# First stage of a vision tower: values move to the keys' PSUM banks, and VectorE's query-key product moves to the end

**Profile.** How to read it: one execution, slowest core, us unless ns; L and a number is a source line. 1 busy time by engine, 2 the same in 40 slices (tenths; PEclk the granted TensorE clock), 3 DMA queues, 4 the chain that set the end, 5 groups by cost and what they waited for, 6 DMA issues and landing times. The chain is left out here.

```text
span 3308.8 us, 84550 instructions
## 1 busy us (share of the span) xinstructions
PE 3017.7 (91%) x32742; PEld 2307.4 (70%) x32827; DVE 2365.4 (71%) x5616; ACT 1632.1 (49%) x3331; POOL 1909.7 (58%) x2093
## 2 busy tenths in 40 slices
PE   6998889479999999999999947799999899999998
PEld 6787778358887888888888722476666666666665
DVE  5788788568888888888888747786333367777775
ACT  4666666326665666666666635434444322222221
POOL 2555555326666666666666634546677256666666
PEclk9999999759999999999999969899999999999999
DMA  5665666455666556665566436323675344787432
GB/s 162 185 207 184 199 194 207 132 118 149 168 163 161 153 145 167 165 167 152 149 163 164 122 118 203 110 64 84 167 175 168 95 85 71 109 116 109 74 55 39
DMA packets 594619, 464.66 MB, mean 140 GB/s; under 512 B 289385, under 2 KB 571549, under 8 KB 593780
## 3 DMA queue, kind: packets, MB, share of 16 engines
q1 hardware_dynamic: 549528, 430.82, 49.9%
q0 software_dynamic: 44736, 29.00, 5.2%
HBM read 230.00 MB, written 212.77 MB: 134 GB/s over the span
## 5 line engine op out<-in xcount | busy, mean ns | idle before, releaser
L2014 POOL DMA_INDIRECT out<-ex_y,ex_rows x248 | 412.6, 1664 | 302.7 <-DVE ex_y L2117 240.5
L872 DVE TENSOR_REDUCE p_mx<-p_psS 98x2 f32<-98x390 f32 (+1 forms) x1024 | 527.4, 557 | 0.0
L818 ACT ACTIVATE p_after<-p_psF 98x392 f32<-98x392 f32 x512 | 254.9, 498 | 479.1 <-PE p_psF L964 479.0
L821 ACT ACTIVATE p_probs<-p_psE 98x392 f32<-98x392 f32 x1024 | 449.0, 495 | 0.0
L866 DVE COPY_PREDICATED p_psS<-p_later,p_psD 98x196 f32<-98x196 uint32 x1024 | 330.6, 362 | 116.0 <-PE p_psS L950 107.5
L767 POOL TENSOR_SCALAR_AFFINE_SELECT p_after<-p_after 98x392 f32<-98x392 f32 x512 | 273.6, 534 | 238.9 <-ACT p_after L818 238.8
L771 POOL TENSOR_SCALAR_AFFINE_SELECT p_probs<-p_probs 98x392 f32<-98x392 f32 x512 | 273.8, 535 | 85.5 <-ACT p_probs L821 79.8
L987 PE MATMUL p_psO<-p_probs,p_v 98*32 98x196 f32 x4096 | 279.4, 345 | 2.1 <-POOL p_probs L771 2.1
L1531 ACT ACTIVATE sh_g<-sh_psG,sh_first_b 128x512 f32<-128x512 f32 (+1 forms) x200 | 135.7, 679 | 286.3 <-PE sh_psG L104 275.4
L1507 POOL DMA_INDIRECT scratch_xe<-sh_xs,sh_sidx x196 | 202.3, 1032 | 74.4 <-issue 55.0
L104 PE MATMUL sh_psG<-sh_xT,sh_first_w1h 128*128 128x512 bf16 (+1 forms) x776 | 231.3, 379 | 13.1 <-DMA sh_blk<-in_blk 11.5
(11 more groups left out here) (293 smaller groups left out, 9309.0 us busy)
## 6 DMA issues: line engine op xcount, KB each, us to landing
scratch_stack<-p_st SPq DMA_DIRECT2D x64, 784.0 KB
p_L<-scratch_stack SPq DMA_DIRECT2D x192, 196.0 KB, 4.3
p_U<-scratch_stack SPq DMA_DIRECT2D x192, 196.0 KB, 4.5
scratch_xe<-p_zero SPq DMA_DIRECT2D x32, 1152.0 KB, 6.0
p_x<-in_x SPq DMA_DIRECT2D x16, 1344.0 KB, 10.7
p_x<-in_x SPq DMA_DIRECT2D x16, 1008.0 KB, 8.9
p_K<-scratch_stack SPq DMA_DIRECT2D x64, 196.0 KB, 4.0
p_vraw<-scratch_v SPq DMA_DIRECT2D x32, 392.0 KB
```

Source lines behind the costliest of these rows:

```text
L818: act.activation(after[c][:].rearrange("p h t -> p (h t)"), psF[:, 0:4 * TILE], ACT.Exp, scale=DK ** -0.5).then_inc(p_ok.sem, 1)
L821: act.activation(probs[c][:, b, :], psE[:, b, 0:PAIR], ACT.Exp, scale=DK ** -0.5).then_inc(p_ok.sem, 1)
L872: nc.vector.tensor_reduce(mx[g1][:, c, 4 * q1 + 2 * b:4 * q1 + 2 * b + 2], own, AX.X, ALU.max).then_inc(s_max.sem, 1)
L2014: nc.gpsimd.indirect_dma_start(out=d["out"], out_offset=bass.IndirectOffsetOnAxis(ap=rows[w][0:height, at:at + 1], axis=0), in_=y[u][0:hei ...
```

**Old kernel.**

| what | value |
|---|---|
| time, median of 3 runs (lowest to highest) | 3303.82 us (3302.6 to 3304.65) |
| time of the profiled execution | 3310.55 us, its span 3308.8 us |
| granted TensorE clock, mean of the span | 0.952 |
| busy in the span: PE / DVE / ACT / POOL | 91% / 71% / 49% / 58% |
| busy from 300 to 400 us: PE / DVE / ACT / POOL | 90% / 81% / 61% / 55% |
| granted TensorE clock from 300 to 400 us | 0.91 |

**Computes.**

```python
out = jnp.einsum('bnp,dp->bnd', patches, W) + b                 # h, the embedding
x = _layernorm(h)
Q = (x @ Wq).reshape(B, S, H, dk).transpose(0, 2, 1, 3)
K = (x @ Wk).reshape(B, S, H, dk).transpose(0, 2, 1, 3)
V = (x @ Wv).reshape(B, S, H, dv).transpose(0, 2, 1, 3)
term1 = jnp.einsum('bhqd,bhkd->bhqk', Q, K)
term2 = jnp.einsum('bhqd,kd->bhqk', Q, r)                       # r: sines and cosines of the position
term3 = jnp.einsum('hd,bhkd->bhk', u, K)[:, :, None, :]
term4 = jnp.einsum('hd,kd->hk', v, r)[None, :, None, :]
scores = (term1 + term3 + _rel_shift(term2 + term4)) / jnp.sqrt(dk)
```

**Patch.** The values go to `psJ[0]`, the tile of the keys, and are formed before the codes. The queries follow the codes, in `psJ[1]`, which they now have to themselves; the keys come last and wait until ScalarE has evicted the values. ScalarE copies the keys to `k32` after both halves of the queries instead of before them. In VectorE's `rotate` the product of queries and shifted keys moves from the first place to the last, and with it the wait for `k32` and the signal that the queries have been read; the memset of the product's last columns comes right behind it. The signal `prods` falls away.

```diff
@@ -184,7 +184,7 @@
         kh_ok, kl_ok = signal("kh"), signal("kl")
         k32_ok, qh_ok, q_used = signal("k32"), signal("qh", 2), signal("q_read_by_dve", 2)
         ab_ok, abh_ok, abl_ok = signal("ab", 2), signal("ab_hi", 2), signal("ab_lo", 2)
-        prods, prod_ok = signal("prods_written"), signal("prod")
+        prod_ok = signal("prod")
         c_ok, c32_ok = signal("c_in_psum"), signal("c32")
         v_ok = signal("v32")
         h0_out, st_out = transfers("h0_stored"), transfers("stack_stored", 2)
@@ -292,7 +292,7 @@
                     if known(n, 0, PAIRS):
                         act.wait_ge(t_ok.sem, t_ok.at(n))
 
-                        act.wait_ge(jq_ok.sem, jq_ok.at(n - 1))
+                        act.wait_ge(jk_ok.sem, jk_ok.at(n - 1))
                         act.wait_ge(nl_ok.sem, nl_ok.at(n - 1))
                         act.activation(nh[:, :, new[u]], psT[:, :, 0:tokens(u)], ACT.Copy).then_inc(nh_ok.sem, 1)
                     if known(n, 0, PAIRS - 2):
@@ -307,14 +307,10 @@
                         act.wait_ge(jv_ok.sem, jv_ok.at(n))
                         act.wait_ge(v_out.sems[u], v_out.at(n - 2, u))
                         act.activation(v32[u][:].rearrange("p t c -> p (t c)"),
-                                       psJ[1][0:WIDE].rearrange("p b c -> p (b c)")[:, 0:C * count(u)], ACT.Copy).then_inc(v_ok.sem, 1)
+                                       psJ[0][0:WIDE].rearrange("p b c -> p (b c)")[:, 0:C * count(u)], ACT.Copy).then_inc(v_ok.sem, 1)
                     if known(n, 0, PAIRS - 1):
                         normalise(n + 1, 1 - u)
                     if known(n, 0, PAIRS):
-                        act.wait_ge(jk_ok.sem, jk_ok.at(n))
-                        act.wait_ge(prod_ok.sem, prod_ok.at(n - 1))
-                        act.wait_ge(kl_ok.sem, kl_ok.at(n - 1))
-                        act.activation(k32[:, :, 0:PAIR], psJ[0][:, :, 0:PAIR], ACT.Copy).then_inc(k32_ok.sem, 1)
                         act.wait_ge(st_out.sems[u], st_out.at(n - 2, u))
                         for m in range(2):
                             act.wait_ge(jq_ok.sem, jq_ok.at(n, m + 1))
@@ -323,6 +319,10 @@
                             act.wait_ge(rt_ok.sem, rt_ok.at(n - 1, m + 1))
                             act.activation(qsw[0:64, m, :], psJ[1][64:128, m, 0:PAIR], ACT.Copy)
                             act.activation(qsw[64:128, m, :], psJ[1][0:64, m, 0:PAIR], ACT.Copy).then_inc(qsw_ok.sem, 1)
+                        act.wait_ge(jk_ok.sem, jk_ok.at(n))
+                        act.wait_ge(prod_ok.sem, prod_ok.at(n - 1))
+                        act.wait_ge(kl_ok.sem, kl_ok.at(n - 1))
+                        act.activation(k32[:, :, 0:PAIR], psJ[0][:, :, 0:PAIR], ACT.Copy).then_inc(k32_ok.sem, 1)
                         act.wait_ge(k32_ok.sem, k32_ok.at(n))
                         act.activation(st[u][:, :, KH, :], k32[:, :, 0:PAIR], ACT.Copy).then_inc(kh_ok.sem, 1)
 
@@ -342,7 +342,7 @@
 
             @block.vector
             def _(dve):
-                for s in (xl_ok, h0_ok, stats_ok, mv_ok, recip_ok, rstd_ok, nl_ok, q_used, rt_ok, prods, prod_ok, c32_ok):
+                for s in (xl_ok, h0_ok, stats_ok, mv_ok, recip_ok, rstd_ok, nl_ok, q_used, rt_ok, prod_ok, c32_ok):
                     s.open(dve)
                 nc.vector.memset(eps[:], EPS)
                 nc.vector.memset(k32[:], 0.0)
@@ -377,7 +377,6 @@
 
                 def position(n, u):
                     if known(n, 1, PAIRS + 1):
-                        dve.wait_ge(k32_ok.sem, k32_ok.at(n - 1))
                         dve.wait_ge(abl_ok.sem, abl_ok.at(n - 2))
                         dve.wait_ge(st_out.sems[1 - u], st_out.at(n - 3, 1 - u))
                         rotate(n - 1, 1 - u, 0)
@@ -404,19 +403,19 @@
                         return nc.vector.scalar_tensor_tensor(rt[:, m, r, :], q, cols[:, m, col:col + 1], rot[:, r, :],
                                                               ALU.add, ALU.mult)
 
-                    last = nc.vector.scalar_tensor_tensor(prod[:, m, :], q, cols[:, m, 0:1], k32[:, m, 1:PAIR + 1],
-                                                          ALU.add, ALU.mult)
-                    if m:
-                        last.then_inc(prods.sem, 1)
                     term(0, q, 1)
                     term(2, q, 1)
-                    if m:
-                        dve.wait_ge(prods.sem, prods.at(n))
-                        nc.vector.memset(prod[:, :, S - 1:PAIR:S], NEVER / DK).then_inc(prod_ok.sem, 1)
                     nc.vector.scalar_tensor_tensor(st[u][:, m, QL, :], q, cols[:, m, 0:1], st[u][:, m, QH, :],
-                                                   ALU.add, ALU.subtract).then_inc(q_used.sem, 1)
+                                                   ALU.add, ALU.subtract)
                     term(1, swapped, 2)
                     term(3, swapped, 2).then_inc(rt_ok.sem, 1)
+                    if m == 0:
+                        dve.wait_ge(k32_ok.sem, k32_ok.at(n))
+                    nc.vector.scalar_tensor_tensor(prod[:, m, :], q, cols[:, m, 0:1], k32[:, m, 1:PAIR + 1],
+                                                   ALU.add, ALU.mult).then_inc(q_used.sem, 1)
+                    if m:
+                        dve.wait_ge(q_used.sem, q_used.at(n))
+                        nc.vector.memset(prod[:, :, S - 1:PAIR:S], NEVER / DK).then_inc(prod_ok.sem, 1)
 
                 dve.wait_ge(w_hi, 1)
                 nc.vector.tensor_tensor(wl[:], w32[:], wh[:], ALU.subtract).then_inc(w_lo, 1)
@@ -487,6 +486,12 @@
                         embed(n + 1, 1 - u)
                     if known(n, 0, PAIRS):
                         pe.wait_ge(nl_ok.sem, nl_ok.at(n))
+                        pe.wait_ge(k32_ok.sem, k32_ok.at(n - 1))
+                        for t in range(count(u)):
+                            cut = slice(new[u].start + t * WIDE, new[u].start + (t + 1) * WIDE)
+                            last = three_products(nc, psJ[0][0:WIDE, t // 2, (t % 2) * C:(t % 2 + 1) * C], [
+                                (nh[:, c, cut], nl[:, c, cut], gh[:, c, 3 * C:], gl[:, c, 3 * C:]) for c in range(2)])
+                        last.then_inc(jv_ok.sem, 1)
                     if known(n, 1, PAIRS + 1):
                         pe.wait_ge(prod_ok.sem, prod_ok.at(n - 1))
                         for t in range(4):
@@ -498,18 +503,12 @@
                     if known(n, 0, PAIRS):
                         pe.wait_ge(q_used.sem, q_used.at(n - 1))
                         pe.wait_ge(qsw_ok.sem, qsw_ok.at(n - 1))
-                        for t in range(count(u)):
-                            cut = slice(new[u].start + t * WIDE, new[u].start + (t + 1) * WIDE)
-                            last = three_products(nc, psJ[1][0:WIDE, t // 2, (t % 2) * C:(t % 2 + 1) * C], [
-                                (nh[:, c, cut], nl[:, c, cut], gh[:, c, 3 * C:], gl[:, c, 3 * C:]) for c in range(2)])
-                        last.then_inc(jv_ok.sem, 1)
-                        pe.wait_ge(k32_ok.sem, k32_ok.at(n - 1))
+                        for m in range(2):
+                            rows(psJ[1][:, m, 0:PAIR], 128 * m, u).then_inc(jq_ok.sem, 1)
+                        pe.wait_ge(v_ok.sem, v_ok.at(n))
                         for m in range(2):
                             last = rows(psJ[0][:, m, 0:PAIR], 2 * C + 128 * m, u)
                         last.then_inc(jk_ok.sem, 1)
-                        pe.wait_ge(v_ok.sem, v_ok.at(n))
-                        for m in range(2):
-                            rows(psJ[1][:, m, 0:PAIR], 128 * m, u).then_inc(jq_ok.sem, 1)
 
                 embed(0, 0)
                 pe.wait_ge(w_lo, 6)
```

**Effect.** The kernel now needs 1.6% less time.

The changed kernel takes 3255.09 us (median of 4 runs, 3243.46 to 3259.43) against 3304.24 us (median of 4 runs, 3302.6 to 3311.64): 49 us less. The ratio is 0.9841, 95% interval 0.9811 to 0.9872. The profiled execution of the changed kernel took 3252.63 us, its span 3250.9 us; the span of before was 3308.8 us, 57.9 us longer.

The account below looks back on a forecast made before the run. No engine is full; a first-stage loop through VectorE, TensorE and ScalarE sets 18.2 us per pair. Savings of 2.07 and 0.80 us average 1.43, taken as 1.3: 32 x 1.3 = 42 us less, 3262 us, range 3238 to 3294.

Parts of the forecast that it names:

- The gap ahead of the codes, filled by the values: TensorE, first stage: values formed in its gap of up to 2.6 us spare ScalarE 1.27 us in every second pair.
- what the change adds: Later release of codes and queries, and VectorE perhaps waiting for normalised tokens; 1.43 us per pair taken as 1.3.
- The copy of the keys out of the way: ScalarE, first stage: the keys' copy no longer stands between values and queries, so VectorE starts 0.80 us earlier per pair.
- The swapped terms may escape GpSimd: VectorE's rotation: two swapped terms, 2.58 us together, may start early enough to avoid colliding GpSimd work; no gain summed.
- VectorE may wait for the normalised tokens instead: ScalarE copies keys twice before evicting the next normalised tokens, so VectorE may wait there; no separate size given.
- The product at the end releases codes and queries later: VectorE's product ends its rotation, releasing codes and queries later; the values, already running, should cover that.
- this way to the slower side: Loop closes through query banks, freed some 1.1 us later per pair, values hiding none: 3339 us; chance of slower 0.06.

**Why the prediction was right, and what it had wrong.**

**The main cause.** The stage goes round in a loop, and before the change TensorE stood idle in every second pair, up to 2.6 us, until VectorE's query-key product let it form the codes; after that its granted clock fell to the lower of its two levels in the middle of the values, and everything behind the values came late. With useless products put into that gap (the values of three tiles, which nobody reads) and nothing else changed, the kernel before took 3275.64 us instead of 3306.21: 31 us less, at a granted clock of 1.00 instead of 0.94. The full change, which puts the values themselves there, gained 49 us. So the gap and the clock alone are worth nearly two thirds of it by the medians, and somewhat less than half by the time per pair of images in one trace each (0.78 of 1.71 us). The Trainium skill, "TensorE: Matmul & The Clock Gate", Part 1, says that a gate sets the clock by how busy TensorE has been of late. The runs agree: 0.94 with the gap left open, 1.00 with it filled.

**What takes it from 31 to 49 us.** Filling the gap with the values needs the other two moves. With the values moved alone the kernel took 3321.85 us, slower than before: the gap was gone, but the keys then waited 2.4 us per pair for the eviction of the values, and the granted clock stayed at 0.94. With VectorE's product last as well it took 3275.26 us, at a clock of 0.97; with the queries set ahead of the keys too, so that they are formed during that eviction, 3255.09 us, at 1.00. In the other order the product last alone gave 11 us where behind the moved values it gave 47. The parts are not additive, so no fixed share belongs to each.

**The gap ahead of the codes, filled by the values: right in place, short in reason and in size.** The prediction said that ScalarE waited 1.27 us for the values because TensorE could start them only after the codes. Started at 304.22 us, 24 products at 0.11 us would have ended at about 306.9 us, before ScalarE had finished its other work at 307.3; but 13 of them followed each other at 0.21 us. So in that pair the late start alone would have cost nothing at the upper clock, and with the useless products in the gap at most 1.2 us of ScalarE's 22.5 us of waiting from 100 to 500 us were left, though the values still stood behind the codes. The prediction does not name the clock. And 1.27 us was one pair's number: those 22.5 us of ScalarE's fell in 11 pairs of that kind, 2.05 us on average. The forecast added the copy of the keys, 0.80 us, in either kind of pair, took the average of the two, 1.43 us, and lowered it to 1.3 us for what the change adds: 32 x 1.3 = 42 us, where 49 us came. With the mean in place of 1.27 the same sum gives (2.05 + 0.80 + 0.80)/2 = 1.8 us per pair; 1.71 us was measured. That this comes so near does not prove it: ScalarE, which no longer waits for the values, now waits 33.7 us for VectorE's statistics instead of 4.2. In the forecast the values' term was worth 20 us and the copy of the keys 26 us; with values and product moved the kernel gained 31 us, the escape of the swapped terms included, and the exchange of queries and keys gave about 18 more. The first term was too small and the second too large by this split, so that the total came out near is in part luck.

**The copy of the keys out of the way, 0.80 us per pair: right in direction, its size not measured alone.** VectorE's wait for the swapped queries fell from 2.5 to 16.0/24 = 0.7 us per pair. With the values and the product moved, but the keys still formed and copied ahead of the queries, it was 2.5 us; the exchange of queries and keys then gave about 18 us by the ratios to before (0.9896 and 0.9841). But the exchange also frees TensorE's keys from their wait, and the useless products in the gap brought VectorE's wait from 55.5 to 24.5 us, from 100 to 500 us, with the copy left where it was (19.0 us of waiting for GpSimd came up instead). So the fall is not the copy's alone.

**The swapped terms may escape GpSimd: right, and leaving them out of the sum did little harm.** They are VectorE's products with the swapped queries, and the mean of one fell from 979 to 661 ns. With a GpSimd operation of no use added to the changed kernel at just that place they took 2.58 us again for two, and the kernel 3264.04 us: 9 us more by the medians, within the uncertainty of the runs. Most of the stall is hidden there: VectorE's wait for the normalised tokens, 18.8 us from 100 to 500 us, was gone. What the stall weighed before the change is open: moving GpSimd's split of the keys out of its way in the kernel before gave 16 us, net of a new wait of 36.9 us for GpSimd and with the clock at 0.97 instead of 0.94.

**VectorE may wait for the normalised tokens instead: right.** That wait appeared, 0.8 us per pair.

**The product at the end releases codes and queries later: covered by the values, as said.** TensorE's wait for the product fell from 28.4 to 5.2 us from 100 to 500 us. Where the values are not moved ahead, the cover is missing: with the product last alone ScalarE's wait for the values rose from 22.5 to 45.1 us. Yet even there the kernel took 3291.95 us, 11 us less than before, so this way to the slower side, forecast at 35 us more, is borne out by no run.

**What was not seen.** Values and keys now share PSUM banks, so the keys wait for the eviction of the values. This wait is 6.6 us from 100 to 500 us in the change, where the queries fill the time, and 50.4 us with the values moved alone (40.1 us with the product last too). And the clock, which the useless products show to be worth 31 us in the kernel before, stands nowhere in the forecast.

**What to carry to other kernels.**

Read what a TensorE gap costs behind it as well as in it: look at the spacing of the matmuls that follow; a gap can be filled with work that is needed anyway, and a trial with useless products tells what the clock is worth. When a buffer's order is changed to fill a gap, look for the wait that goes with the buffer to its new neighbour, and put independent work there too. A term read from one round of a loop is to be checked against the mean of its group: here 1.27 us stood for 2.05. A total that comes out right does not show that its terms were.

**What the runs showed of the hardware.**

VectorE's operation with two inputs in SBUF took longer while GpSimd worked on SBUF, and the same operation with one input in PSUM did not: before the change 979 ns against 614 ns on average for equal shapes, and 661 against 619 ns once GpSimd ran mostly at another time. In the trace of before, from 100 to 500 us, the swapped terms that ran beside a GpSimd operation took 1342 ns on average and the others 613 ns; the unswapped ones beside GpSimd took 610 ns. A tiny operation can pay too, as the groups of one line show, two of before and two of after:

```profile
L375 DVE SCALAR_TENSOR_TENSOR p_nmr<-p_mv,p_rstd 112x4 f32<-112x4 f32 x11 | 14.8, 1347 | 0.4
...
L375 DVE SCALAR_TENSOR_TENSOR p_nmr<-p_mv,p_rstd 112x3 f32<-112x3 f32 x11 | 2.3, 208 | 0.4
```

```profile
L375 DVE SCALAR_TENSOR_TENSOR p_nmr<-p_mv,p_rstd 112x3 f32<-112x3 f32 x12 | 13.7, 1139 | 0.4
...
L375 DVE SCALAR_TENSOR_TENSOR p_nmr<-p_mv,p_rstd 112x4 f32<-112x4 f32 x11 | 1.8, 163 | 0.4
```

Four columns took 1347 ns on average when GpSimd's last splits ran beside them, and 163 ns when they did not. The change did not remove this stall, it moved it: after it the three columns of the other kind of pair meet the splits, at 1139 ns against 208 ns before. The Trainium skill, "SBUF — State Buffer", section "Who interferes with whom", says that a VectorE instruction with two SBUF inputs contends with a GpSimd instruction that reads SBUF, and that one with at most one such input outside certain modes does not; these rows agree. GpSimd pays too: the split of the keys took 2000 ns on average in the kernel with the added operation, and 1677 ns in the changed one. Before the change one of its last splits, at 307.81 us, took 4.46 us beside a VectorE operation of 2.94 us with two inputs in SBUF (L353); the mean of these splits was 2371 ns before and 1675 ns after.

A kernel became 31 us faster by 18 matmuls of no use in every second of 32 pairs; 20 us (16 x 1.27) was the most that the one pair shown had promised.
